# Key and value projections as 64-row tiles, key tiles beside the scores, some maxima in the score banks, and spots on GpSimd

**Profile.** How to read it: one execution, slowest core, us unless ns; L and a number is a source line. 1 busy time by engine, 2 the same in 40 slices (tenths; PEclk the granted TensorE clock), 3 DMA queues, 4 the chain that set the end, 5 groups by cost and what they waited for, 6 DMA issues and landing times.

```text
span 563.9 us, 11508 instructions; the slowest of 8 cores (559.6 to 563.9 us)
## 1 busy us (share of the span) xinstructions
PE 530.4 (94%) x4489; PEld 412.5 (73%) x4489; DVE 385.9 (68%) x475; ACT 361.0 (64%) x481; POOL 340.1 (60%) x273
## 2 busy tenths in 40 slices
PE   7978999999989899999989899999989999987997
PEld 6757777778767677778777677777777777665775
DVE  3874657685878868677768687776858674646563
ACT  4566777766667667677656666775756667673351
POOL 1636868585767657685747667685737577683000
PEclk9999999999999999999999999999989999997999
DMA  8530000013000200022000200020000160010000
GB/s 199 175 96 27 2 1 2 0 32 78 1 1 10 53 12 1 1 43 66 2 10 1 51 11 2 1 52 1 1 10 8 29 192 1 1 53 1 1 1 5
DMA packets 29957, 17.46 MB, mean 31 GB/s; under 512 B 19064, under 2 KB 27088, under 8 KB 29904
## 3 DMA queue, kind: packets, MB, share of 16 engines
q1 hardware_dynamic: 29504, 16.42, 11.6%
q10 hardware_dynamic: 400, 0.31, 0.3%
HBM read 14.50 MB, written 2.23 MB: 30 GB/s over the span
## 4 chain that ended last, share of the span: by engine, by line
PE 70%; DVE 21%; issue 3%; ACT 2%; DMA 2%; POOL 1%; SPq 0%; DVEq 0%; ACTq 0%; POOLq 0%
PE ps L620 28%; PE ps L730 16%; PE ps L714 12%; PE ps L691 8%; DVE negmp L1255 6%; DVE l L1326 2%; DVE kl L1239 2%; DMA v<-ctx_T 2%; POOL acc L584 1%; PE ps L744 1%; DVE ff_w L1410 1%; DVE ff_w L1433 1%; DVE shift L1281 1%; DVE o L1374 1%; PE ps L765 1%
## 5 line engine op out<-in xcount | busy, mean ns | idle before, releaser
L584 POOL TENSOR_TENSOR acc<-acc,prob 128x512 f32<-128x512 f32 x216 | 287.4, 1331 | 131.9 <-ACT prob L1031 107.5
L1255 DVE TENSOR_REDUCE negmp<-ps 128x2 f32<-128x1024 f32 x128 | 156.0, 1222 | 78.5 <-PE ps L691 78.5
L1031 ACT ACTIVATE prob<-ps 128x1024 f32<-128x1024 f32 x128 | 124.3, 1021 | 66.5 <-PE ps L714 66.5
L1045 ACT ACTIVATE ps<-shift 128x1024 f32<-128x1024 f32 x125 | 126.3, 1031 | 2.0 <-DVE shift L1281 2.0
L730 PE MATMUL ps<-prob,v 128*64 128x256 f32 x1024 | 120.1, 388 | 0.0
L714 PE MATMUL ps<-q,kh 64*128 64x256 f32 x1024 | 103.7, 281 | 4.8 <-DVE ps L1288 2.8
L730 PEld LDWEIGHTS ps<-prob,v 128*64 128x64 f32 x1024 | 71.6, 139 | 41.2 <-issue 7.0
L714 PEld LDWEIGHTS ps<-q,kh 64*128 64x128 f32 x1024 | 84.8, 187 | 6.8 <-issue 3.6
L620 PE MATMUL ps<-wv_s,ctx_hi 128*128 128x256 f32 x512 | 83.4, 285 | 3.6 <-DVE negmp L1255 2.6
L620 PE MATMUL ps<-ctx_hi,wk_s 128*128 128x512 f32 x256 | 76.4, 421 | 5.1 <-DVE kl L1239 3.0
L620 PEld LDWEIGHTS ps<-wv_s,ctx_hi 128*128 128x128 f32 x512 | 71.3, 193 | 9.2 <-DVE negmp L1255 5.8
(11 more groups left out here) (190 smaller groups left out, 467.4 us busy)
## 6 DMA issues: line engine op xcount, KB each, us to landing
v<-ctx_T SPq DMA_DIRECT2D x6, 512.0 KB, 11.0
wq_raw<-L_xattn_Wq SPq DMA_DIRECT2D x4, 256.0 KB, 4.2
wv_raw<-L_xattn_Wv SPq DMA_DIRECT2D x4, 256.0 KB, 4.4
ff_w<-ctx_T SPq DMA_DIRECT2D x2, 512.0 KB, 13.1
wo<-L_xattn_Wo SPq DMA_DIRECT2D x8, 128.0 KB, 2.2
wk_raw<-L_xattn_Wk SPq DMA_DIRECT2D x3, 256.0 KB, 3.0
gate_rounded<-ff_w SPq DMA_DIRECT2D x22, 32.0 KB, 2.0
up_rounded<-ff_w SPq DMA_DIRECT2D x22, 32.0 KB, 1.8
```

The costliest lines, as they stand in the source:

```text
L584: pool.tensor_tensor(at, prob_of(b - 1) if k == 1 else at, prob_of(b), ALU.add).then_inc(acc_ok, 1)
L1031: act.activation(prob[:, d % PRING, :, :, :].rearrange("p h i q -> p h (i q)"), duo_banks(d), ACT.Exp)\
L1045: act.activation(duo_banks(d).rearrange("p h (i q) -> p h i q", i=2), shift[:, u % 2, :, :].unsqueeze(2).to_broadcast([P, 2, 2, S]), ACT.C ...
L1255: dve.tensor_reduce(negmp[:, slot_q(pair_of(u)), :, qt, at], maxima_banks(g, qt), AX.X, ALU.max, negate=True)\
```

**Starting point.**

| | us |
|---|---|
| median of 3 executions | 566.83 (565.05 to 579.08) |
| profiled execution | 565.62 |
| its span on the slowest core | 563.9 |
| spans of the eight cores | 559.6 to 563.9 |
| TensorE busy (matmuls) | 530.4 (94%) |
| VectorE busy | 385.9 (68%) |
| ScalarE busy | 361.0 (64%) |
| GpSimd busy | 340.1 (60%) |

**Task.**

```python
x = x + xattn(layernorm(x), ctx)      # x (2, 256, 256), ctx (2, 4096, 256)
x = x + attn(layernorm(x))            # latent attention over 256 rows, with decay
x = x + ffn(layernorm(x))             # FP4 rounding of rows and weights, silu gate

def xattn(Q, ctx, Wq, bq, Wk, bk, Wv, bv, Wo, bo):    # 16 heads of 64
    q = (ctx_scale * (Q @ Wq + bq)).reshape(bs, 256, 16, 64)   # ctx_scale = 1/8
    k = (ctx @ Wk + bk).reshape(bs, 4096, 16, 64)
    v = (ctx @ Wv + bv).reshape(bs, 4096, 16, 64)
    a = softmax(einsum('nlhd,nshd->nhls', q, k))
    return einsum('nhls,nshd->nlhd', a, v).reshape(bs, 256, 1024) @ Wo + bo
```

**Patch.**

- Keys: where a key projection was six matmuls of 128 rows and 512 columns, it is now 24 of 64 rows and 256 columns. They stand one by one between the score matmuls of a step, on the other half of the array's rows. So that a score matmul always has the same half beside it, a step works through head 0 first and then head 1, and its two exponentials and seeds go by head, not by pairs of blocks. Keys are projected seven steps ahead, one step's keys in each step.
- Values: both halves of a piece are projected together, in 64-row matmuls on either half of the array, and then with the halves exchanged.
- Maxima: some are put into score banks, and those of the next step's first half are computed a step early, between the two runs of the value projection.
- Spots and the small subtraction behind them are made on GpSimd; the steps of VectorE and ScalarE stand in another order; the small products stand between the blocks of probabilities times values, and rounding of the last layer's weights is spread over other steps.
- Steps without keys left to project (the last seven) keep the scores as they were.

```diff
@@ -63,12 +63,13 @@
     LAST_ALONE = 0
     LAST_BY_DVE = (3, 5, 7, 9, 11, 13, 14, 15)
     LEAD = PPC + 1
-    KLEAD = LEAD + 1
+    KLEAD = LEAD + 2
     VLEAD = PPC
-    KRING = PPC + 3
+    KRING = PPC + 4
+    PAIRED = N - KLEAD
     VRING = PPC + 1
     DUOS = NB // 2
...
@@ -205,9 +207,23 @@
 
         ps = st.enter_context(nc.psum_tensor("ps", [P, 8, 512], F32))
         work = [ps[:, i, :] for i in range(8)]
-        duo_banks = lambda d: ps[:, 1 + 2 * (d % DUOS):3 + 2 * (d % DUOS), :]
-        maxima_banks = lambda g, qt: ps[:, 3:5, :] if qt and g <= PPC else ps[:, 5:7, :]
-        prob_of = lambda b: prob[:, b // 2 % PRING, :, b % 2, :]
+        score_bank = lambda n, h, i: ps[:, 1 + (2 * h + i // 2 if n < PAIRED else i // 2 * 2 + h), :]
+        by_head = lambda d: d // 2 < PAIRED
+        group_banks = lambda d: ps[:, 1 + 2 * (d % 2):3 + 2 * (d % 2), :]
+        step_probs = lambda n: prob[:, 2 * n % 4:2 * n % 4 + 2, :, :]
+        group_probs = lambda d: step_probs(d // 2)[:, d % 2, :, :].rearrange("p (k i) q -> p k (i q)", k=2) if by_head(d) \
+            else step_probs(d // 2)[:, :, 2 * (d % 2):2 * (d % 2) + 2, :].rearrange("p h i q -> p h (i q)")
+
+        def maxima_banks(g, qt):
+
+            if g <= PPC:
+                return ps[:, 3:5, :] if qt else ps[:, 5:7, :]
+            if qt == g % 2 and g < N - 1:
+                return ps[:, 1:3, :] if qt else ps[:, 3:5, :]
+            return ps[:, 5:7, :]
+
+        prob_of = lambda b: step_probs(b // NB)[:, :, b % NB, :]
+        exps_before = lambda b: 2 * (b // NB) + (2 if b // NB < PAIRED else b % NB // 2 + 1)
         bank_O = ps[:, 7, 0:S]
 
...
@@ -270,52 +287,45 @@
 
 
 
-        ROUND_FROM, ROUND_EVERY = 4, 8
...
+        def rows_of(n):
+
+            keys = [("k", n + KLEAD)] if n + KLEAD < N else []
+            if n % 2 == 0 and n + VLEAD < 2 * QUADS * PPC * CHUNKS:
+                keys += [("v", n + VLEAD), ("v", n + VLEAD + 1)]
+            return keys
+
+        def columns_of(n):
+
+            u, keys = n // PPC - 1, []
+            if 0 <= u < UNITS - 1 and n % PPC == 1:
+                keys.append(("l", u))
+            for kind, at in (("m", shift_at), ("q", query_at), ("a", factors_at), ("y", output_at)):
+                if n in at:
+                    keys.append((kind, at[n]))
+            if n == N:
+                keys = [("l", UNITS - 1)] + keys + [("kvT", 0)]
+            if n == N + 2:
+                keys += [("y", PAIRS - 1), ("y2", PAIRS - 1), ("wc", 0)]
+            return keys
 
         STEPS = range(0, N + 3)
...
+            def make_spots(u):
+
+                pool.wait_ge(negm_ok, u + 1)
+                pool.wait_ge(ident_ok, 1)
+                pool.wait_ge(*filled("m", u - 1))
+                pool.tensor_tensor(spots[:, :, :], ident[:, :].unsqueeze(1).to_broadcast([P, 2 * QT, P]),
+                                   negm[:, slot_q(pair_of(u)), chunk_of(u), :].bitcast(F32).unsqueeze(2)
+                                   .to_broadcast([P, 2 * QT, P]), ALU.mult).then_inc(spots_ok, 1)
+
...
                     pool.wait_ge(xn_ok, QT)
                     pool.tensor_tensor(y[:, :, :], y[:, :, :], bo_t[:, :].unsqueeze(1).to_broadcast([P, QT, D]), ALU.add)\
                         .then_inc(bo_ok, 1)
+                if b % NB == NB - 1 and n % PPC == 1 and n // PPC + 1 < UNITS:
+                    make_spots(n // PPC + 1)
...
@@ -607,7 +637,7 @@
             def begin(*key):
 
                 if bank_no[index[key]] in (5, 6) and key in maxima_before:
-                    pe.wait_ge(max_ok, 2 * maxima_before[key])
+                    pe.wait_ge(max_ok, maxima_before[key])
                 wait(pe, free_of(*key), turn_no[index[key]])
                 return bank_of(*key)
 
...
@@ -653,26 +683,58 @@
 
             def project_v(h):
...
+            SPLITS = [(a, b, kt) for a, b in ((0, 0), (1, 0), (0, 1)) for kt in range(KT)]
+
+            def project_v_rows(h, swapped):
+
+                gv = h // 2
                 t, first = gv // (CHUNKS * PPC), gv % (CHUNKS * PPC) * PIECE
-                dst = begin("v", h)
-                if gv % (CHUNKS * PPC) == 0 and half == 0:
-                    pe.wait_ge(wv_ok, 2 * t + 2)
-                if t == 0:
-                    pe.wait_ge(*lows_of(gv))
+                if not swapped:
+                    for part in (h, h + 1):
+                        begin("v", part)
+                    if gv % (CHUNKS * PPC) == 0:
+                        pe.wait_ge(wv_ok, 2 * t + 2)
+                    if t == 0:
+                        pe.wait_ge(*lows_of(gv))
+                else:
+                    pe.wait_ge(v_half, (h - VLEAD) // 2 + 1)
+                tiles = ((1, 0), (0, 1)) if swapped else ((0, 0), (1, 1))
                 for k in range(2):
-                    at = first + (2 * half + k) * P
-                    last = three(dst[:, k * QUAD:(k + 1) * QUAD],
-                                 lambda a, b, kt: (ctx_part(b, at, P, kt), wv_s[:, t % 2, a, kt, :]), clear=(k == 0))
-                last.then_inc(w_ps, 1)
+                    for i, (a, b, kt) in enumerate(SPLITS):
+                        for rows, half in tiles:
+                            at = first + (2 * half + k) * P
+                            last = mm(bank_of("v", h + half)[:, k * QUAD:(k + 1) * QUAD],
+                                      ctx_part(b, at, P, kt)[heads[rows]], wv_s[heads[rows], t % 2, a, kt, :],
+                                      start=(not swapped and k == 0 and i == 0), stop=(swapped and i == len(SPLITS) - 1),
+                                      skip_group_check=True)
+                            if swapped and k == 1 and i == len(SPLITS) - 1:
+                                last.then_inc(w_ps, 1)
+                if not swapped:
...
+                for i, (a, b, kt) in enumerate(SPLITS):
+                    both = i == 0 and j >= 2
+                    last = mm(dst if both else dst[:, 0:S], wq_s[:, a, kt, j % 2 * P:(j % 2 + 1) * P],
+                              xnT[:, b, :, :].rearrange("p k q -> p (k q)") if both else xnT[:, b, kt, :], start=(i == 0),
+                              stop=(i == len(SPLITS) - 1), skip_group_check=True)
+                last.then_inc(w_ps, 1)
...
@@ -684,9 +746,12 @@
                 if 0 < g <= PPC:
                     pe.wait_ge(max_ok, 2 * g + qt - 1)
                 if g > PPC:
-                    pe.wait_ge(max_ok, 2 * g + qt)
-                    for bank in (5, 6) if qt == 0 else ():
-                        wait(pe, w_free[bank], bank_no[:seen_at[g - LEAD]].count(bank))
+                    pe.wait_ge(max_ok, 2 * g + qt - (0 if qt == 0 or g == N - 1 or g % 2 == 0 else 1))
+                    if qt == g % 2 and g < N - 1:
+                        pe.wait_ge(exp_ok, 2 * (g - LEAD) + 1 if qt else 2 * (g - LEAD))
+                    elif qt != g % 2:
+                        for bank in (5, 6):
+                            wait(pe, w_free[bank], bank_no[:seen_at[g - LEAD]].count(bank))
                 for h in range(2):
                     last = mm(maxima_banks(g, qt)[:, h, :], q1[heads[h], slot_q(j), qt * P:(qt + 1) * P],
                               kh[heads[h], g % KRING, :], start=True, stop=True)
@@ -696,29 +761,66 @@
 
                 dst = begin("m", u)
                 pe.wait_ge(spots_ok, u + 1)
+                if u:
+                    pe.wait_ge(exp_ok, 2 * (PPC * u - 1) + (1 if PPC * u - 1 < PAIRED else 2))
                 mm(dst[:, :], ones_r[:, :], spots[:, :, :].rearrange("p c q -> p (c q)"), start=True, stop=True)\
                     .then_inc(w_ps, 1)
 
+            def score(n, h, i, k, q):
+
+                return mm(score_bank(n, h, i)[:, i % 2 * S:(i % 2 + 1) * S],
+                          k[heads[h], n % KRING, i * P:(i + 1) * P], q[heads[h], slot_q(pair_of(unit_of_piece(n))), :],
+                          start=False, stop=False, skip_group_check=True)
+
+            PASSES = ((kh, q1), (kl, q1), (kh, q2))
+
+            def scores_and_keys(n, h):
+
+                g, rows = n + KLEAD, heads[1 - h]
+                u = unit_of_piece(g)
+                if h == 0:
+                    begin("k", g)
+                    if g % PPC == 0 and chunk_of(u) == 0:
+                        pe.wait_ge(wk_ok, 2 * (pair_of(u) + 1))
+                    if u == 2:
+                        pe.wait_ge(ctx_h, KT * (chunk_of(u) * PPC + g % PPC + 1))
+                        pe.wait_ge(*lows_of(chunk_of(u) * PPC + g % PPC))
+                    pe.wait_ge(*freed("k", n))
+                    pe.wait_ge(*freed("q", pair_of(unit_of_piece(n))))
+                pe.wait_ge(*seeded(2 * n + h))
+                work_of = [(i, k, q) for i in range(NB) for k, q in PASSES]
+                for slot, (i, k, q) in enumerate(work_of):
+                    a, b, kt = SPLITS[slot // 2]
+                    half = slot % 2 * S
+                    if slot == 0 and h == 1:
```

(207 more changed lines are left out.)

85 lines of the change are left out of this document (40 added, 45 removed).

**Outcome.** Run time went up by 1.9%.

| | before | after |
|---|---|---|
| median of 4 executions, us | 567.17 | 576.95 |
| range, us | 565.05 to 579.08 | 575.77 to 579.27 |
| after / before | | 1.0192 (95% interval 1.0159 to 1.0226) |

The kernel became 1.9% slower. It was forecast at 553 us.

What follows compares the result with a forecast made beforehand. TensorE was taken to bound the attention loop, busy 425.0 of 440 us. From 566.8 us, 9 for seams and 7 for waits came off and 2 of new costs were added: about 553 us, between 543 and 567.

Steps and rivals of the forecast that it cites:

- TensorE bounds the loop, and no other engine is near: Attention loop, 40 to 480 us: TensorE busy 425.0 of 440 us; VectorE, ScalarE and GpSimd 313, 300 and 299.
- Twice as many matmuls with half the rows cost nothing, and the missing seams give 9 us: Key and value projections: doubled matmuls should be free; fewer seams between 64-row and 128-row work save some 9 us.
- my 0.3 us for each period of two steps: Attention loop: estimated saving from removed seams between 64-row and 128-row work, some 9 us over 31 periods.
- Of 10.9 us of waits for VectorE's reductions, 7 come back: First maxima in the loop: early maxima, score banks and spots leaving VectorE should recover 7 of 10.9 us of waits.
- The new order on ScalarE and the semaphore between the halves cost 2 us in all: Loop steps: semaphore mostly covered by maxima; exponential, key eviction and seed inside 3.3 to 4 us of TensorE work.
- The rival that I named: Score banks held 2.9 us a step; 0.4 us seed waits in 62 steps add 25 us: 576 us; slower, chance 0.10.
- Start and tail stay: Before and after the steady loop: the time of the kernel's start and tail was expected to stay unchanged.

**Why the prediction was wrong.**

The forecast was 553 us, 14 us less than before; the change cost 10 us (567.17 to 576.95 us). **The main cause is one queue's order.** The value projection in 64-row tiles finishes both halves of a piece at the same moment, ScalarE evicts both (0.6 us each) and only then writes the seed (the negated maxima on which scores are added up) that the second head's scores of the next step wait for. TensorE loses 0.59 us in every odd step, 14.2 us over 48 of the 64 steps. With one of the two evictions moved to VectorE and nothing else changed, these waits shrank to a tenth of a microsecond each, and the kernel went from 575.94 to 562.91 us, from slower than before (ratio 1.015) to faster (0.9923), both with a small edit of the last steps in them. With the values again as 128-row matmuls, so that one eviction came 1.36 us ahead of the other, no scores waited for that seed, and the kernel took 573.35 us, with the other seams back. What follows goes through the steps of the prediction.

- *TensorE bounds the loop, and no other engine is near.* Right as to totals: with the 15.6 us of spots taken off GpSimd and put back on VectorE the kernel took 581.94 us, no faster. But totals say nothing on the order of a queue. ScalarE was busy for 299 of 440 us (from 40 to 480 us), before and after, and yet in the changed kernel it held TensorE up 28 times in that stretch.

- *Twice as many matmuls with half the rows cost nothing, and the missing seams give 9 us.* Right, and too small. In 48 steps score and key work no longer meets seams of 0.33 to 0.43 us around each pair of maxima, but 0.23 us. The time of these steps less waits fell by about 11 to 12 us (373.7 us with 11.1 us of waits before, 374.5 us with 14.2 us for seeds and 9.4 us for VectorE after), where my 0.3 us for each period of two steps gave 7. With keys again as separate 128-row matmuls, three behind each half of a step's scores, the kernel took 601.0 us, so the tiles do carry this, though that kernel has more seams than the one before. The Trainium skill says in TensorEngine Tiling (Array Packing), Key Properties, that changing the tiling mode drains TensorE; the trace agrees, with 0.43 us for maxima ahead of 128-row keys in the kernel before against 0.23 us ahead of 64-row scores or keys in the changed one.

- *Of 10.9 us of waits for VectorE's reductions, 7 come back.* Wrong. In 48 steps 11.1 us of such loss became 9.4 us in another shape: three long waits (4.3 us together in the waits list of core 0), and 0.24 us in 21 of 24 periods ahead of the maximum that is computed a step early, which starts 0.26 us behind the end of VectorE's reduction of the maximum before it. That second part is read from the trace and was not tried.

- *The new order on ScalarE and the semaphore between the halves cost 2 us in all, since exponential, key eviction and seed fit into 3.3 to 4 us of other TensorE work.* This is the step that failed: 14.2 us in 48 steps. The sum left out the value evictions, which stand in the same queue ahead of the second head's seed, and it counted from the end of the scores. The seed cannot start before the evictions, and these not before the whole value projection, which ends only when the next step begins: 2 x 0.6 + 1.03 us plus starts, against 1.48 us of scores and keys and 0.24 us of maxima. The rival that I named, with a chance of 0.10 for a slower kernel, had TensorE waiting for a seed, 0.4 us in each of 62 steps, and gave 576 us. Its mechanism was another: score banks held too long, with exponential, maximum and seed of one bank in a chain, and no word of value evictions. That it came so near to 576.95 us is luck: the wait was 0.59 us in every second step, and about 9 us of the time were lost elsewhere.

- *Start and tail stay.* Wrong by about 9 us. The first exponential came 2.4 us later, since the first scores now share their run with a key projection whose bank is still being evicted (1.56 us of it) and the first head's scores take the whole of a dense run; the next 16 took 1.5 us more, by the same waits as the loop (with one value eviction on VectorE this stretch took 58.1 us in place of 60.0); the stretch from the 113th to the last took 48.5 and not 43.7 us. With two of the new waits of the last steps taken out it still took 47.8 us. What holds the other 4 us stays open. The trace of core 0 shows where TensorE waits there: 7.4 us for seeds against 4.5 before, one of them behind a step of VectorE that now stands ahead of the seed and waits 5.33 us for TensorE. No run put that step back.

Together, in the 48 steps: about -11.5 us of seams, -1.7 us of waits for VectorE, +14.2 us of waits for seeds, which is about zero (1.0 us; the stage itself gives 0.8); and 9 us at the ends. Set against the forecast of -9, -7, +2 and nothing at the ends, the 24 us between 553 and 577 us are roughly 12 us of waits for seeds, 5 us of waits for VectorE that did not come back, and 9 us at the ends, less 2.5 us that the seams gave more.

**What to carry to other kernels.**

When a change makes two results ready at the same moment that were ready one after the other, write out the queue of the engine that takes them, up to the next thing on it that the busiest engine needs, and count from the moment when they are ready. An engine that is busy 68% of the time can still be late in every period. The Trainium skill advises in TensorEngine Tiling (Array Packing), PSUM Bottleneck, to use both ScalarE and VectorE to evict PSUM once tiling has packed TensorE; here that one move was worth 13.0 us of 576, though ScalarE was busy for only 63% of the span: it was the order of its queue that counted.

Read the time that a wait costs from start to start: the idle column gave 0.34 us where 0.59 us were lost, because matmul records overlap the gap behind them. And a share of the chain (14% for GpSimd) is no limit until taking work away has shown one.

**What the runs showed of the hardware that I had not expected.**

- Pairs of 64-row matmuls on the two halves of the array start together (a score and a key matmul both at 254.31 us) or within 0.05 us (252.00 and 252.05), and follow each other at 0.12 us for 256 columns, be it a score beside a key or two value tiles; the two always write different banks here. A 128-row matmul of 256 columns also takes 0.12 us. So halving rows and doubling the count is free here, and the step from 64-row to 128-row work and back costs 0.1 to 0.2 us each time.
- ScalarE's evictions of 512 columns took 0.60 us alone, and two of them back to back 1.09 us. The Trainium skill gives in ScalarE: Activation LUTs, What ACT_TABLE_LOAD costs, for an ACTIVATE with immediate scale and bias, 186 ns and 0.833 ns per element, less about 93 ns for one that follows directly: an estimate by it is 0.61 us and 1.13 us. The trace agrees within 0.01 and 0.04 us.
